# First attention stage: stacking loads in two halves behind the landings of the maxima, and zeros, later loads and three scatters put behind such landings too

## The chip, the core and the metric

The kernel runs on one core of a Trainium2 chip. The metric is the device time of one execution in microseconds (us), taken as the median of several runs.

## What is computed

The reference is a transformer of two layers over 8 batches of 512 rows of 128 numbers, in float32. Each layer is an attention with residual and then a mixture of experts with residual. The change touches the first attention alone:

```python
q = (x @ Wq.T + bq)...; k = (x @ Wk.T + bk)...; v = (x @ Wv.T + bv)...   # 16 heads of 8
a1 = softmax(einsum('bhnd,bhmd->bhnm', q1, k1) * scale)                 # heads 0..7
a2 = softmax(einsum('bhnd,bhmd->bhnm', q2, k2) * scale)                 # heads 8..15
out = concatenate([x1 - lv * x2, x2]) @ Wp.T + bp                       # x1 = a1 v1, x2 = a2 v2
...
x = x + L0_attn(layernorm(x)); x = x + L0_ffn(layernorm(x))             # 8 experts, top 2, capacity 1280
x = x + L1_attn(layernorm(x)); x = x + L1_ffn(layernorm(x))             # 8 experts, top 4, and a shared one
```

## The kernel before

One list of work units, made by `schedule()`, sets the order on all engines: each engine's program walks the list and emits what is its own. In the first attention a batch `b` (0 to 7) has four groups `Gr = 4b + g`, each of four of the 16 heads, and a group has four key blocks `kb`. The place `at = 4g + kb` runs from 0 to 15 in a batch. At each place TensorE (PE) makes four score tiles for the row maxima, two groups ahead (`scores`, L1125, reduced on VectorE by L1733), four transposed score tiles for the exponentials of the present group (`exp`, L1145, taken by ScalarE at L1482), and the products with the values (`pv`, L1154). `beside` and `behind` say which smaller units stand at each place.

The maxima of a group go a long way before its exponentials can start, since they must stand in two extra rows of the stacked queries:

- `parts` (GpSimd, L2258) splits the 16 maxima into a high and a low part when the last of them is reduced,
- `shift` turns them on PE (L1133), ScalarE copies them (L1476), and SyncE (SP) writes them to memory, 16 KB (L1025, `dm<-xT`),
- `land` (GpSimd, L2270, `all_r<-dm`, two transfers of 8 KB) waits for that write and brings them into `qst`,
- the first `exp` of the group waits for both landings (semaphore `a_ms`).

In what follows "the write" of a group is its `dm<-xT`, and "the landing" of a group is that of its two `all_r<-dm`. By their place in the batch the groups are called 4b, 4b+1, 4b+2 and 4b+3. `land(4b+1)`, `land(4b+2)`, `land(4b+3)` and `land(4b+4)` stand at the places 2, 6, 10 and 14.

The other traffic of this stage:

- `stack` (GpSimd, L2249): the queries and keys of the next batch, about 2.1 MB in eight transfers of 256 or 288 KB, at the places 0, 1, 2, 2, 3, 3, 4, 5 (four of queries, then four of keys). All land on one semaphore, and they wait until the last exponential tile of batch b-1 is made.
- `q_rows` and `k_rows` (SP, L1004 to L1018): queries and keys of batch b+2 to memory, five transfers of 256 KB, near the places 14 and 15.
- `clear` (SP, L1032): zeros into the expert row buffer `rows_in`, 1 MB at each of the places 9 and 13.
- `late` (SP, L965): 14 loads of inputs and later weights, at the places with `kb` 2 and 3 of batches 0 to 2.
- `scatter` (GpSimd, L2319): rows of batch b-2 to their experts, two indirect transfers per tile of 128 rows, at the places 8, 10, 12, 14, and in the last batch at 7, 8, 9, 10.

In the last batch `weights` and `rows` (GpSimd, L2349 and L2334) follow at the places 11 to 15: gathers for the first passes of the expert stage, whose first PE instruction is L1216.

Of the kernel before, what the change touches and what calls it, by code (L numbers as in the profile page):

```python
# [15 lines left out]
NB = 8  # L16
# [33 lines left out]
NG = 4 * NB  # L50
# [76 lines left out]
def schedule():  # L127
# [85 lines left out]
    def behind(b, at):  # L213
# [9 lines left out]
        if b + 1 < NB:  # L223
            for m, when in enumerate((0, 1, 2, 2, 3, 3, 4, 5)):
                if when == at:
                    add("stack", b + 1, m)
# [24 lines left out]
        if b > 1:  # L251
            if at == 6:
                add("rows_at", p - 1)
            for t, when in enumerate((7, 8, 9, 10) if b == NB - 1 else (8, 10, 12, 14)):
                if at == when:
                    add("scatter", p - 1, t)
# [37 lines left out]
    for Gr in range(NG):  # L294
        b, g = Gr // 4, Gr % 4
        for kb in range(4):
# [26 lines left out]
            if kb in (2, 3) and g and 2 * (3 * b + g - 1) + kb - 2 < LATE:  # L323
                add("late", 2 * (3 * b + g - 1) + kb - 2)
    for j in order_of(NG - 1):
# [270 lines left out]
def program(nc, T, out):  # L596
# [198 lines left out]
    def misc_free(*use):  # L795
# [78 lines left out]
    a_zq, a_st0 = Load(nc, "a_zq"), Load(nc, "a_st_first")  # L874
    a_dq, a_dk, a_dm, a_st, a_ones, a_ms = (
        [Load(nc, f"a_{n}{i}") for i in range(2)] for n in ("dq", "dk", "dm", "st", "ones", "ms"))
    a_eo = [Load(nc, f"a_eo{i}") for i in range(NEO)]
# [32 lines left out]
    def stacked(Gr):  # L910

        b = Gr // 4
        return a_st0.at(8) if Gr == 0 else a_st[b % 2].at(8 * (b // 2 + 1))

# [48 lines left out]
    def sync_program():  # L963
# [11 lines left out]

        def late(n):

            if n in (0, 3, 4, 5, 6):
                b = 3 if n == 0 else n + 1
# [19 lines left out]
        def q_rows(b):  # L999
            i = b % 2  # L1000
            if b >= 2:
                SP.wait_ge(*stacked(4 * b - 5))
            SP.wait_ge(*s_hi.at("q", b))
# [4 lines left out]
        def k_rows(b):  # L1008
            i = b % 2
            if b == 0:  # L1010
                return
            if b >= 2:
                SP.wait_ge(*stacked(4 * b - 5))
            SP.wait_ge(*s_hi.at("k", b))
# [12 lines left out]
        def clear(b, half):  # L1027
            SP.wait_ge(*s_id.at("zrow"))
            h = list_of(b)
            at = 512 * (b - EARLY * h)  # L1030
# [1129 lines left out]
    def pool_program():  # L2160
# [70 lines left out]
        def stack(b, m):  # L2231
            i, part, m = b % 2, m // 8, m % 8
            a, n = m // 2 % 2, m % 2
            sem, pairs = (a_st0, slice(0, 2)) if b == 0 and part == 0 else (a_st[i], slice(0 if b else 2, 8))
            if b >= 2:
                POOL.wait_ge(*st_done(b - 2))
            else:
                POOL.wait_ge(*s_za.at(b))
                POOL.wait_ge(*s_zp.at(b))
# [211 lines left out]
```

## Time and profile before

| | us |
|---|---|
| median of 3 runs (1603.36 to 1607.33) | 1603.77 |
| the profiled execution | 1593.27 |
| its span | 1591.9 |
| first attention, from the span's start to the first L1216 | 501.93 |
| PE busy over the span | 1488.6 |

Times below are counted from the start of the span. In a list of waits a row says which engine and line waited for which, the total in us, how often, and the longest. In a timeline a row gives start, length, engine, line and operation, and in brackets the idle time before it with what ended it; neighbours of one kind are merged ("x3"), and a merged row's length runs from the first to the last of them.

### The profile page before, as it was taken

Reading aid. Unit: us, or ns where it says so; the run is one execution under the profiler, and the core shown is the slowest. Engines: PE = TensorE matmul, PEld = TensorE weight load, DVE = VectorE, ACT = ScalarE, POOL = GpSimd, SP = SyncE. Lnnn points to the kernel's source line nnn. Section 1 sums busy time; section 2 is a strip of 40 time slices with the busy share of each in tenths; the row PEclk is TensorE's granted clock in tenths of the full one; section 3 lists DMA queues with packets and bytes.
Section 4 is the critical chain, followed back from the end, with each engine's and each line's share of the span. In section 5 each row is a group of like instructions: output and inputs, shape, how many; then the busy total and the mean of one; then the engine's idle time right before and its main releaser. Section 6 shows DMA issues by size and latency. Waiting matters only on the chain.

```text
span 1591.9 us, 26780 instructions
## 1 busy us (share of the span) xinstructions
PE 1488.6 (94%) x8976; PEld 885.9 (56%) x8976; DVE 1085.2 (68%) x3464; ACT 952.4 (60%) x2490; POOL 757.7 (48%) x1250
## 2 busy tenths in 40 slices
PE   4898899899998999999999999999999999998999
PEld 2333333333334999886556565656555565655566
DVE  5887888898893577544766767676776777573433
ACT  4576677777775433444776657575776757573221
POOL 7313354454435776563554646363554534342332
PEclk7798999999999999999999999999999999998999
DMA  7546845674515666872000000000000000020321
GB/s 154 67 126 112 137 125 104 105 133 114 89 36 173 186 196 199 274 219 71 6 10 1 15 2 15 1 15 1 8 8 2 14 1 2 1 54 1 92 68 54
DMA packets 76029, 118.95 MB, mean 75 GB/s; under 512 B 18795, under 2 KB 39533, under 8 KB 75885
## 3 DMA queue, kind: packets, MB, share of 16 engines
q0 software_dynamic: 33952, 67.69, 20.3%
q1 hardware_dynamic: 41504, 48.76, 10.7%
q8 instruction: 73, 1.20, 0.3%
q10 hardware_dynamic: 436, 0.79, 0.1%
q14 instruction: 64, 0.52, 0.1%
HBM read 77.84 MB, written 39.45 MB: 74 GB/s over the span
## 4 chain that ended last, share of the span: by engine, by line
PE 60%; DVE 14%; ACT 9%; DMA 9%; POOL 4%; issue 3%; ACTq 0%; POOLq 0%; DVEq 0%
PE bank L1344 6%; ACT ar L1572 6%; PE pS L1311 5%; DMA dm<-xT 5%; PE bank L1324 4%; DVE mx L1733 4%; PE bank L1353 4%; PE bank L1154 4%; PE pS L1125 3%; PE pS L1230 3%; PE bank L1244 3%; PE pS L1231 3%; PE bank L1281 3%; PE bank L1296 3%; DMA all_r<-dm 3%
## 5 line engine op out<-in xcount | busy, mean ns | idle before, releaser
L2373 POOL TENSOR_SCALAR ar<-ar,rd 128x512 f32<-128x512 f32 (+3 forms) x512 | 263.9, 535 | 309.6 <-DVE rd L2105 309.4
L1572 ACT ACTIVATE ar<-ar,nm 128x512 f32<-128x512 f32 (+3 forms) x512 | 285.0, 558 | 165.5 <-DVE nm L2096 165.2
L1733 DVE TENSOR_REDUCE mx<-pS 128x1 f32<-128x512 f32 x512 | 323.1, 682 | 59.9 <-PE pS L1125 59.7
L2096 DVE CUSTOM_DVE_ANT_0 ar<-pS,maskf 128x512 f32<-128x512 f32 (+3 forms) x512 | 228.3, 483 | 17.1 <-PE pS L1311 15.2
L1482 ACT ACTIVATE ar<-bank 128x512 f32<-128x512 f32 x342 | 195.9, 597 | 71.3 <-PE bank L1145 63.9
L1125 PE MATMUL pS<-all_r 64*128 64x512 f32 x512 | 214.2, 492 | 5.9 <-DVE mx L1733 4.1
L1324 PE MATMUL bank<-identr,all_r 128*128 128x128 f32 x1280 | 200.4, 287 | 11.6 <-ACT ar L1582 6.9
L1324 PEld LDWEIGHTS bank<-identr,all_r 128*128 128x128 f32 x1280 | 132.8, 142 | 111.8 <-issue 79.0
L1125 PEld LDWEIGHTS pS<-all_r 64*128 64x128 f32 x512 | 91.7, 196 | 151.6 <-DVE mx L1733 144.8
L1311 PE MATMUL pS<-ar 64*128 64x512 f32 (+3 forms) x1024 | 173.3, 457 | 0.0
L1145 PE MATMUL bank<-all_r 64*128 64x512 f32 x342 | 149.1, 472 | 18.0 <-DMA all_r<-dm 17.2
L1344 PE MATMUL bank<-ar 128*64 128x512 f32 (+3 forms) x1024 | 152.5, 440 | 0.6 <-ACT ar L1582 0.6
L1154 PE MATMUL bank<-ar 128*32 128x512 f32 x1024 | 144.5, 635 | 0.0
L1582 ACT COPY ar<-bank 128x512 f32<-128x512 f32 (+3 forms) x256 | 106.1, 415 | 50.6 <-PE bank L1324 50.6
L1957 DVE TENSOR_TENSOR ar<-pS,ar 128x256 f32<-128x256 f32 (+1 forms) x184 | 67.5, 380 | 96.1 <-ACT ar L1521 95.2
L2112 DVE COPY ar<-bank 128x512 f32<-128x512 f32 (+3 forms) x256 | 123.0, 481 | 11.5 <-PE bank L1324 11.4
L2105 DVE RECIPROCAL rd<-den 128x2 f32<-128x2 f32 x256 | 41.8, 163 | 121.9 <-ACT ar L1572 118.4
L1482 ACT ACTIVATE ar<-pS 128x512 f32<-128x512 f32 x170 | 101.6, 598 | 33.9 <-PE pS L1145 32.7
L1311 PEld LDWEIGHTS pS<-ar 64*128 64x128 f32 x1024 | 88.4, 186 | 56.5 <-issue 31.1
L1521 ACT ACTIVATE ar<-pS 128x256 f32<-128x256 f32 (+1 forms) x184 | 64.5, 351 | 76.3 <-PE pS L1231 75.1
L1344 PEld LDWEIGHTS bank<-ar 128*64 128x64 f32 x1024 | 68.3, 137 | 74.0 <-issue 59.3
L2270 POOL DMA_DIRECT2D all_r<-dm x64 | 38.7, 610 | 148.2 <-DMA dm<-xT 147.9
(285 smaller groups left out, 2782.9 us busy)
## 6 DMA issues: line engine op xcount, KB each, us to landing
rows_in<-zrow SPq DMA_DIRECT2D x16, 1024.0 KB, 4.3
ar<-gd SPq DMA_DIRECT2D x16, 512.0 KB, 6.5
all_r<-dk POOLq DMA_DIRECT2D x28, 256.0 KB, 6.7
dk<-xT SPq DMA_DIRECT2D x21, 256.0 KB, 3.0
dq<-xT SPq DMA_DIRECT2D x16, 256.0 KB, 2.8
rows_out<-ar SPq DMA_DIRECT2D x32, 128.0 KB, 2.0
all_r<-dq POOLq DMA_DIRECT2D x14, 288.0 KB, 6.6
all_r<-dq POOLq DMA_DIRECT2D x14, 256.0 KB, 4.5
```

What stands on the lines that cost most here:

```text
L1125: M.matmul(bS[n % 3], qst[b % 2][rows, i, 128 * qb:128 * qb + 128], kst[b % 2][rows, i, :], start=True, stop=True).then_inc(*s_sc.inc(Gr, c))
L1145: M.matmul(bST[n % 3], kst[b % 2][rows, i, 128 * kb:128 * kb + 128], qst[b % 2][rows, i, :], start=True, stop=True).then_inc(*s_st.inc(Gr, ...
L1154: M.matmul(bO[32 * j:32 * j + 32, :], vst[b % 2][:, kb, 4 * g + j, :], pt[s_pv.no[Gr, kb, j] % NPT], start=(kb == 0), stop=(kb == 3)).then ...
L1311: M.matmul(pS[s][:, 512 * a:512 * a + w], yT[i][0][head, 128 * qb:128 * qb + 128], yT[i][1][head, 0:w], start=True, stop=True).then_inc(*s ...
L1324: ins = M.transpose(tbank[a][:, at_:at_ + 128].bitcast(F32R), pr_r[pi][:, 128 * t:128 * t + 128], identr[:, :])
L1344: ins = M.matmul(bank[2][64 * a:64 * a + 64, 128 * kb:512], v1[b % 2][:, kb, 64 * h:64 * h + 64], w, start=(kb == 0), stop=(kb == 3))
L1482: S.activation(pt[n % NPT], bST[n % 3], ACT.Exp, scale=QK_SCALE).then_inc(*s_ex.inc(Gr, kb, j))
L1572: S.activation(p, p, ACT.Exp, bias=nm1[:, c:c + 1], scale=-1.0, accum_out=den1[:, c:c + 1]).then_inc(*s_e1.inc(u, a))
L1733: V.tensor_reduce(mx[Gr % 2][:, col:col + 1], bS[n % 3], AX.X, ALU.max, negate=True).then_inc(*s_mx.inc(Gr, c))
L2096: V.tensor_tensor_reduce(pr_[pi][:, 0:w], pS[u % 2][:, 512 * a:512 * a + w], maskf[:, 512 - w:512], -0.125, 3e38, ALU.add, ALU.min, accum_ ...
L2112: V.tensor_copy(pT4[i][:, 3 - qb:4, w:w + 128], tbank[1][:, 0:w].rearrange("p (t n) -> p t n", n=128)).then_inc(*s_td.inc(u, 1))
L2373: G.tensor_scalar(p, p, rd1[:, c + a:c + a + 1], 1.0, ALU.mult, ALU.mult).then_inc(*s_p1.inc(u, a))
```

## The change

- `stack` of a batch beyond the first becomes sixteen transfers of half the size. Part 0 (head pairs 0 to 3, which groups g = 0 and 1 use) has its queries at place 2 and its keys at place 3; part 1 (pairs 4 to 7) has them at 6 and 10. At 2, 6 and 10 they stand right behind that place's `land`. Part 1 has a semaphore of its own, `a_st_late`, and each part waits only for the exponential tiles of the groups that used its half of the buffer. `q_rows` and `k_rows` wait for both parts.
- `late` waits for the landing of group Gr+1, and `clear` for that of group 4b+3 (first half) or 4b+4 (second half; never beyond the last).
- In the last batch the scatters stand at 7, 10, 10, 10 instead of 7, 8, 9, 10.

```diff
-            for m, when in enumerate((0, 1, 2, 2, 3, 3, 4, 5)):
+            for m, when in enumerate((2, 2, 2, 2, 3, 3, 3, 3, 6, 6, 6, 6, 10, 10, 10, 10)):
                 if when == at:
                     add("stack", b + 1, m)
...
-            for t, when in enumerate((7, 8, 9, 10) if b == NB - 1 else (8, 10, 12, 14)):
+            for t, when in enumerate((7, 10, 10, 10) if b == NB - 1 else (8, 10, 12, 14)):
...
-                add("late", 2 * (3 * b + g - 1) + kb - 2)
+                add("late", 2 * (3 * b + g - 1) + kb - 2, Gr)
...
     def stacked(Gr):
         b = Gr // 4
+        if b and Gr % 4 >= 2:
+            return a_st_late[b % 2].at(8 * ((b + 1) // 2))
         return a_st0.at(8) if Gr == 0 else a_st[b % 2].at(8 * (b // 2 + 1))
...
-        def late(n):
-
+        def behind_land(Gr):
+
+            SP.wait_ge(*a_ms[Gr % 2].at(2 * (Gr // 2 + 1)))
+
+        def late(n, Gr):
+
+            behind_land(Gr + 1)
...
         def q_rows(b):
             if b >= 2:
+                SP.wait_ge(*stacked(4 * b - 7))
                 SP.wait_ge(*stacked(4 * b - 5))
...
         def clear(b, half):
             SP.wait_ge(*s_id.at("zrow"))
+            behind_land(min(4 * b + 3 + half, NG - 1))
...
         def stack(b, m):
             i, part, m = b % 2, m // 8, m % 8
-            sem, pairs = (a_st0, slice(0, 2)) if b == 0 and part == 0 else (a_st[i], slice(0 if b else 2, 8))
+            if b:
+                sem, pairs = ((a_st, a_st_late)[part][i], slice(4 * part, 4 * part + 4))
+            else:
+                sem, pairs = (a_st[0], slice(2, 8)) if part else (a_st0, slice(0, 2))
             if b >= 2:
-                POOL.wait_ge(*st_done(b - 2))
+                POOL.wait_ge(*s_st.at(4 * b - 7 + 2 * part, 3, 3))
```

The order on GpSimd in a middle batch, from a batch's second to its third `land`. `all_r<-dm` is `land`, `all_r<-dq` and `all_r<-dk` are the stacking of queries and keys, `mp<-mx` is `parts`, `ln_` is a layer norm. Before:

```order
L2249 DMA all_r<-dq 16x8x512
L2249 DMA all_r<-dq 18x8x512
L2270 DMA all_r<-dm 2x8x128 x2
L2249 DMA all_r<-dq 16x8x512
L2249 DMA all_r<-dq 18x8x512
L2210 TENSOR_SCALAR ln_ve<-ln_mv 128x4
...
L2258 CAST mp<-mx 128x4x4
...
L2249 DMA all_r<-dk 16x8x512 x3
...
L2249 DMA all_r<-dk 16x8x512
L2270 DMA all_r<-dm 2x8x128 x2
```

The same place now:

```order
L2283 DMA all_r<-dm 2x8x128 x2
L2262 DMA all_r<-dq 16x4x512
L2262 DMA all_r<-dq 18x4x512
L2262 DMA all_r<-dq 16x4x512
L2262 DMA all_r<-dq 18x4x512
L2220 TENSOR_SCALAR ln_ve<-ln_mv 128x4
...
L2271 CAST mp<-mx 128x4x4
...
L2262 DMA all_r<-dk 16x4x512 x4
...
L2283 DMA all_r<-dm 2x8x128 x2
```

Nothing stands ahead of the first `land` of the piece any more, and between it and the next one only half the bytes; the other half follows behind the next two.

The order on SP in batch 1, from the write of group 7 to the write of group 9, with the semaphores waited for. Before:

```order
L1025 DMA dm<-xT 32x128 [waits a_ms1,misc_by_act]
L1032 DMA rows_in<-zrow 128x4x512
L965 DMA wo<-in_wo 128x1024
L965 DMA gw<-in_gw 128x768
L1025 DMA dm<-xT 32x128 [waits a_ms0,misc_by_act]
L1032 DMA rows_in<-zrow 128x4x512
L1004 DMA dq<-xT 16x8x512 [waits qk_high,a_st1]
```

Now:

```order
L1034 DMA dm<-xT 32x128 [waits a_ms1,misc_by_act]
L1042 DMA rows_in<-zrow 128x4x512 [waits a_ms1]
L967 DMA wo<-in_wo 128x1024
L967 DMA gw<-in_gw 128x768
L1034 DMA dm<-xT 32x128 [waits misc_by_act]
L1042 DMA rows_in<-zrow 128x4x512 [waits a_ms0]
L1012 DMA dq<-xT 16x8x512 [waits qk_high,a_st_late1,a_st1]
```

The order on SP is the same; the zeros, and what is queued behind them, start only when the maxima just written have landed.

The order on GpSimd in the last batch, where `rows_in<-xs` is `scatter` and `ar<-in_wx`, `ar<-rows_in` are the gathers of the expert stage. Now:

```order
L2332 DMA rows_in<-xs,sidx 24576x128 x2
L2283 DMA all_r<-dm 2x8x128 x2
L2332 DMA rows_in<-xs,sidx 24576x128 x6
L2362 DMA ar<-in_wx,widx 128x1536
L2347 DMA ar<-rows_in,ridx 128x128 x2
```

Before, six of these eight scatters stood ahead of that last `land` and two behind it; now two stand ahead and six behind.

## Rows read from the trace of the kernel before

**Rows 1.** Page, chain that ended last: shares of the span by line

```profile
PE bank L1344 6%; ACT ar L1572 6%; PE pS L1311 5%; DMA dm<-xT 5%; PE bank L1324 4%; DVE mx L1733 4%; PE bank L1353 4%; PE bank L1154 4%; PE pS L1125 3%; PE pS L1230 3%; PE bank L1244 3%; PE pS L1231 3%; PE bank L1281 3%; PE bank L1296 3%; DMA all_r<-dm 3%
```

**Rows 2.** Waits between 45 and 505 us: total us, times, longest

```profile
PE bank L1145 <- DMA all_r<-dm: 17.2, 10, 3.7
PE pS L1145 <- DMA all_r<-dm: 10.6, 4, 4.8
...
POOL all_r L2270 <- DMA dm<-xT: 147.9, 29, 9.5
```

**Rows 3.** Windows, batches 1 to 6: length; busy PE, PEld, DVE, ACT, POOL; PEclk, DMA share, GB/s

```profile
98.84:159.21 60.37, 53.36 (x322) 21.18 (x316) 47.28 (x96) 42.37 (x87) 15.48 (x33) 0.92 0.67 132
159.21:216.35 57.14, 51.72 (x324) 21.67 (x320) 49.44 (x113) 42.04 (x88) 24.69 (x52) 0.97 0.64 121
216.35:270.82 54.47, 50.67 (x326) 21.41 (x320) 48.73 (x112) 41.92 (x88) 26.94 (x54) 1.00 0.62 116
270.82:327.87 57.05, 51.65 (x327) 21.53 (x320) 48.79 (x112) 42.28 (x88) 26.93 (x54) 0.97 0.60 110
327.87:382.68 54.81, 50.77 (x327) 21.43 (x320) 48.74 (x112) 41.92 (x88) 26.96 (x54) 1.00 0.66 115
382.68:438.59 55.91, 51.08 (x322) 21.39 (x316) 47.78 (x104) 40.41 (x83) 23.93 (x49) 0.97 0.58 112
```

**Rows 4.** The same waits in batches 3 and 5

```profile
PE pS L1145 <- DMA all_r<-dm: 1.7, 1, 1.7
...
PE bank L1145 <- DMA all_r<-dm: 1.9, 2, 1.3
```

**Rows 5.** DMA between 286 and 307 us: queues (packets, MB), then issues to landing

```profile
q0 software_dynamic: 1542, 1.97, 88.2%
q1 hardware_dynamic: 91, 0.03, 6.7%
...
dm<-xT SPq DMA_DIRECT2D x1, 16.0 KB, 8.2
```

**Rows 6.** DMA between 315 and 319 us, issues to landing

```profile
rows_in<-zrow SPq DMA_DIRECT2D x1, 1024.0 KB, 4.2
...
dm<-xT SPq DMA_DIRECT2D x1, 16.0 KB, 1.4
```

**Rows 7.** Timelines of GpSimd and PE, groups 17 and 18

```profile
290.51 1.15 POOL L2270 DMA_DIRECT2D all_r<-dm  x2 [6.05 <-DMA dm<-xT]
291.63 1.18 POOL L2249 DMA_DIRECT2D all_r<-dq  x2
...
295.32 1.71 POOL L2249 DMA_DIRECT2D all_r<-dk  x3
...
306.69 0.61 POOL L2270 DMA_DIRECT2D all_r<-dm  x1 [6.12 <-DMA dm<-xT]
...
309.60 0.50 PE L1145 MATMUL bank<-all_r 64*128 64x512 f32 x1 [3.14 <-DMA all_r<-dm]
```

**Rows 8.** Timelines of SP and PE, groups 7 and 9 (batch 1)

```profile
145.12 0.32 SPq L1025 DMA_DIRECT2D dm<-xT  x1
...
153.41 0.66 PE L1145 MATMUL bank<-all_r 64*128 64x512 f32 x1 [1.12 <-DMA all_r<-dm]
...
168.93 1.16 SPq L1016 DMA_DIRECT2D dk<-xT  x2
...
172.69 17.39 SPq L1025 DMA_DIRECT2D dm<-xT  x2
...
183.57 0.49 PE L1145 MATMUL bank<-all_r 64*128 64x512 f32 x1 [2.23 <-DMA all_r<-dm]
```

**Rows 9.** Timelines of GpSimd, SP and PE at the end of the last batch

```profile
475.12 1.14 POOL L2319 DMA_INDIRECT rows_in<-xs,sidx  x1 [0.52 <-issue]
...
476.94 1.00 SPq L1032 DMA_DIRECT2D rows_in<-zrow  x2
...
482.94 1.32 POOL L2270 DMA_DIRECT2D all_r<-dm  x2
...
487.80 0.79 PE L1145 MATMUL bank<-all_r 64*128 64x512 f32 x1 [3.74 <-DMA all_r<-dm]
...
488.98 0.95 POOL L2334 DMA_INDIRECT ar<-rows_in,ridx  x1 [0.76 <-DMA rows_in<-xs,sidx]
...
501.93 0.34 PE L1216 MATMUL bank<-identr,all_r 128*128 128x128 f32 x2 [0.77 <-ACT oT L1488]
```

More of the change, by code:

```diff
@@ L874, in program @@
     a_zq, a_st0 = Load(nc, "a_zq"), Load(nc, "a_st_first")
-    a_dq, a_dk, a_dm, a_st, a_ones, a_ms = (
-        [Load(nc, f"a_{n}{i}") for i in range(2)] for n in ("dq", "dk", "dm", "st", "ones", "ms"))
+    a_dq, a_dk, a_dm, a_st, a_st_late, a_ones, a_ms = (
+        [Load(nc, f"a_{n}{i}") for i in range(2)] for n in ("dq", "dk", "dm", "st", "st_late", "ones", "ms"))
     a_eo = [Load(nc, f"a_eo{i}") for i in range(NEO)]
@@ L1012, in k_rows @@
             if b >= 2:
+                SP.wait_ge(*stacked(4 * b - 7))
                 SP.wait_ge(*stacked(4 * b - 5))
```

## The prediction

> **What bounds the kernel now.** I read the chain of waits first. It is a mixed chain: PE leads it, but two transfers of a few KB, the write of the maxima (`dm<-xT`, 5% of the span) and their landing (`all_r<-dm`, 3%), hold 8% of 1591.9 us, though both exist in the first attention alone [rows 1]. The list of waits for that stage says what of this costs PE anything: 14 waits of L1145 for the landing, 17.2 + 10.6 = 27.8 us [rows 2]. GpSimd waits far more for the write, 147.9 us [rows 2], but that is idle time of an engine with nothing else to do there; only the 27.8 us stand on the path.
>
> The windows, cut at the write of each batch's first group, give the price of these waits with all that they drag along. Six batches with the same work take from 54.47 to 60.37 us [rows 3]. Batches 3 and 5 have a granted clock of 1.00 (2.4 GHz) throughout and waits of 1.7 and 1.9 us [rows 3, 4]; less these they take 54.47 - 1.7 = 52.8 and 54.81 - 1.9 = 52.9 us. So a batch without such waits takes 52.85 us. The four others have a mean clock of 0.92 to 0.97, since after a wait PE is granted the lower level (1.2 GHz) for a while: right behind the 2.23 us before 183.57 [rows 8], as behind the other longer waits. VectorE is busy 48.7 of the 54.5 us of batch 3 [rows 3], so a clean batch of 52.85 still leaves it 4 us; it is the next bound, not yet this one.
>
> **Why the landing is late.** Group 18 shows it. Its write is issued at 298.2 and needs 8.2 us, in a stretch in which queue q0 (GpSimd's, nearly all of it stacking) moves 1.97 MB and SP's q1 only 0.03 MB [rows 5]. The write of the next group, with nothing beside it, needs 1.4 us [rows 6]. Then come about 0.3 us until GpSimd issues `land`, 0.6 us to the second of its two transfers [rows 7] and about 2.0 us to its landing: 309.60 - 306.69 = 2.9 us in all [rows 7]. PE would have started at 309.60 - 3.14 = 306.5, so the write may take 306.5 - 2.9 - 298.2 = 5.4 us before anyone waits.
>
> **The change part by part.**
>
> *Stacking of part 0 (places 2 and 3).* Ahead of group 18's write GpSimd issues two whole query transfers (at 291.63) and three of keys (from 295.32) and one more of keys behind it: 0.54 + 1.0 MB [rows 7]. In the two halves it is four half queries and four half keys, 0.54 + 0.5 MB, and the queries start with the landing of group 17, which itself comes earlier. The rate in that stretch is 1.97 MB between about 290 and the write's landing at 306.4, 120 KB/us [rows 5]; I allow 110 to 140. Half the keys, 0.5 MB from 295.3, drain in 3.6 to 4.5 us, by 299 to 300. The write issued at 298.2 then lands in 1.4 us at best and, with the remaining drain ahead of it, in about 3: at most 300 + 1.4 - 298.2 = 3.2 us, against 5.4 us that it may take. The wait of the 4b+2 groups goes. That is 7 of the 14 waits (batches 0 to 6), 17.1 of their 27.8 us.
>
> *Nothing ahead of land(4b+1).* Group 9's write, at 172.69, stands behind two query stacks, 768 KB of keys written by SP from 168.93 and two late loads, and PE waits 2.23 us [rows 8]. Two query stacks (0.54 MB, some 4 us at the rate above) leave. What comes instead is 1 MB of zeros, 4.2 us alone [rows 6], which until now are issued before the landing of group 4b+4 and now after it, some 5 us later but still 8 us before the write of 4b+1; they and the query and key writes are then in one row. PE would start at 183.57 - 2.23 = 181.3, 8.65 us after the write [rows 8], so this write may take 5.7 us. I expect 2 to 4 us, and no wait.
>
> *Late loads and zeros behind a landing.* Group 7's wait, 1.12 us at 153.41, is of this kind: zeros and two weight loads of 0.9 MB go out right behind it and compete with its landing [rows 8]. Waiting for the landing removes it. What is queued behind these waits on SP is the next write (a whole group later, some 11 us) and `q_rows`, whose data come after place 14's landing anyway. Cost nothing; if the landing of 4b+4 were 2 us later than now, `q_rows` and `k_rows` would move by as much, and nobody reads them for a quarter of a batch.
>
> *More issues on GpSimd.* 8 more transfers in each of 7 batches, 56 x 0.59 us (1.18 us for two, [rows 7]) = 33 us of GpSimd time. GpSimd is busy 27 of 54 us [rows 3] and idles before nearly every `land` [rows 2]. Delay for `parts`: at place 10 four key stacks (2.4 us) stand ahead of a scatter and of `parts(4b+4)`; 1 to 2 us of this is cover. Bound: 0 to 1 us a batch. I take 0.
>
> *Part 1 (places 6 and 10).* 1.05 MB between landings that never waited except group 7's. The write of 4b+3 comes some 8 us behind the queries of place 6, which need 4 to 5 us. I take 0.
>
> *The last batch.* Group 31's write takes its 2 us, yet `land` is issued only at 482.94, because GpSimd works off six scatters of about 1.3 us from 475.12 on; PE waits 3.74 us [rows 9]. With two scatters ahead, `land` is issued near 479, and the wait goes. In return the last scatter is issued about 1 us later, near 487, the 2 MB of zeros move from 476.94 to behind the landing, about 482, and so lie beside the scatters. The first row gather waited 0.76 us for a scatter and stands at 488.98 [rows 9]; it may now stand near 491. The expert stage would begin 3.7 us and a little earlier than 501.93, near 497. From 491, two gathers at 1.26 us and 3 us to land end at 496.5. There is hardly any cover left, and I charge 1 us (0 to 3).
>
> **The sum.** Batches 1 to 6: 60.37 + 57.14 + 54.47 + 57.05 + 54.81 + 55.91 - 6 x 52.85 = 339.75 - 317.1 = 22.6 us. Their waits are 18.8 us of this; the rest, 3.8 us over six spells at the lower clock, is 0.65 us a spell. Batch 0 has what 27.8 leaves over these 18.8 and the last batch's 3.7, 5.3 us, the longest of 4.8 among it [rows 2]; with one spell 6.0. The last batch gives 3.7 + 0.65 - 1 = 3.4. All of it is 32.0 us. I keep 1.5 us back for remainders of the kind that the landing of group 17 still shows. **Forecast gain: 30.5 us**, span 1561.4. The profiled execution (1593.27) is 10.5 us under the median of the runs, and nothing says that these waits differ between them, so the gain is taken off the median: 1603.8 - 30.5 = 1573.3.
>
> **A rule on the queues.** The row on group 18 shows 16 KB on q1 needing 8.2 us while q0 drains [rows 5], against 1.4 us alone [rows 6]. The Trainium skill (DMA: Bandwidth & Descriptors, "Queues, rings and completion order") says that each DMA engine takes turns between the queues at packet granularity, so that a short transfer on one queue would wait for about one packet of the other on each engine, and not for its backlog. By that rule the moved stacks would not be what delays the write. The trace does not bear this out here, with its 8.2 us.
>
> **Rivals.**
>
> *A write that half the stacks still catch (0.17).* Against the drain above stands that the four half keys are issued in the same 2 to 3 us before the write as the three whole ones are now, and the first half of the transfers may be all that matters. Then the seven 4b+2 waits stay at about two thirds: 17.1 us of waits and 5 spells of 0.65 make 20, two thirds of it 14, and the gain is 30.5 - 14 = 16.5: 1587.
>
> *Own queue, not the stacks (0.08).* The write is slow for another reason than the stacks' backlog, as if the two queues took turns fairly. Then of all the terms only the last batch's (3.4) and group 7's (1.1 + 0.65) stay: gain 5, 1599. The rule above is named beside this one. Against it: every slow write has stacks or 1 MB and more on its own queue around it, and the others take 1.4 us.
>
> *Slower: collisions three times a batch (0.09).* The halves and the freed zeros now go out at the same moments, behind the landings of 4b+2, 4b+3 and 4b+4. If a half transfer held the DMA engines as long as a whole one, the writes of 4b+3 and 4b+1 would meet the 8.2 us that 4b+2 meets now. Write plus 2.9 is 11.1 us. Group 7 may take 153.41 - 1.12 - 145.12 = 7.2 us, so 3.9 us of wait; group 9 may take 8.65, so 2.45. With two spells of 0.65 this is 7.7 us a batch, for 7 batches 54 us, while the 4b+2 waits (20 us) stay as well: 30.5 - 20 - 54 = 43 us slower, 1647. It decides from 30.5/7 = 4.4 us a batch on, or 1.5 us if the 4b+2 waits stay. The Trainium skill (same page, "Rules for kernel authors") asks to coalesce small transfers, with a fixed cost of about 2 us each; these are 128 KB, the trace shows whole ones of 256 KB issued three in 1.71 us [rows 7] and so overlapping, and no run so far has halves.
>
> *VectorE takes it over (0.04).* If a batch without waits were bound by VectorE at more than 52.85, the gain shrinks; two batches at full clock show 52.85 reached, and at 54 it would be 30.5 - 7 = 23.5: 1580.
>
> **Numbers.** The forecast has 0.62, with a range of its own from 1567 (all 34.5 us and 2 us of shorter clean batches) to 1583. The range of 8 in 10 reaches to the first rival: 1567 to 1590. About 0.3%, or 4.8 us, is what a measurement of this kernel can tell from no change: faster 0.84 (forecast, first and last rival, and a little of the second), within 0.3% 0.08, slower 0.08.
>
> **What would show it.** In the changed profile: waits of L1145 for `all_r<-dm` under 5 us in sum; writes of 4b+2 landing in 2 to 4 us instead of 6 to 8, those of 4b+1 in 2 to 4; batches of 53 us with a granted clock of 1.00; the first L1216 near 471. Wrong would be: writes of 4b+3 or 4b+4 above 4 us, `parts` behind stacks with PE waiting for L1133, or PE waiting for the first row gathers behind 471.

## The result, and the profile after

Ten executions of the changed kernel have a median of 1555.69 us (1554.51 to 1570.25), ten of the kernel before 1600.74 (1596.04 to 1607.33). The medians lie 45 us apart. The ratio is that of the means, 0.9738 with a 95% interval of 0.9707 to 0.9769, about 42 us, since three of the ten executions after took over 1562 us. The profiled execution took 1554.04 us (span 1552.8), against 1593.27 (1591.9) for the one of before. The forecast was 1573.3 us with a range from 1567 to 1590, so the direction and the place were right and the kernel came out 18 us faster than forecast, outside the range.

The shares by engine in the chain of waits of the changed kernel:

```profile
PE 63%; DVE 21%; ACT 9%; issue 3%; POOL 2%; DMA 1%; ACTq 0%; POOLq 0%; DVEq 0%
DVE mx L1743 8%; PE bank L1354 6%; ACT ar L1582 6%; PE pS L1321 5%; PE bank L1334 4%; PE bank L1164 4%; PE pS L1135 4%; PE bank L1363 4%; PE bank L1254 4%; PE pS L1240 4%; PE pS L1241 3%; PE bank L1291 3%; PE bank L1306 3%; PE bank L1402 3%; PE bank L1155 2%
```

The two transfers of the maxima, 5% and 3% of the chain before [rows 1], are gone from it. In their place stands VectorE's reduction of the scores (`mx`, L1743, 4% before). Before, DMA had 9% and VectorE 14%:

```profile
PE 60%; DVE 14%; ACT 9%; DMA 9%; POOL 4%; issue 3%; ACTq 0%; POOLq 0%; DVEq 0%
```

The longest waits of PE between 45 and 470 us, changed kernel (total us, times, longest), answer to [rows 2]:

```profile
PE bank L1105 <- DVE att L1754: 2.9, 5, 0.6
PE bank L1094 <- DVE att L1762: 2.5, 7, 0.5
PE pS L1135 <- DVE mx L1743: 2.0, 6, 0.6
```

L1155, which was L1145, waits for no landing at all: 27.8 us have become none. What remains are waits of half a microsecond for VectorE.

The windows of batches 1 to 6, in the columns of [rows 3]:

```profile
93.09:144.70 51.61, 50.10 (x321) 20.79 (x316) 47.49 (x97) 41.84 (x87) 19.68 (x41) 1.00 0.67 154
144.70:197.43 52.73, 50.60 (x327) 21.32 (x320) 48.70 (x112) 41.91 (x88) 28.86 (x60) 1.00 0.56 132
197.43:250.20 52.77, 50.63 (x327) 21.32 (x320) 48.70 (x112) 41.92 (x88) 31.16 (x62) 1.00 0.53 120
250.20:302.92 52.72, 50.59 (x325) 21.33 (x320) 48.70 (x112) 41.92 (x88) 31.20 (x62) 1.00 0.50 119
302.92:355.68 52.76, 50.66 (x327) 21.31 (x320) 48.71 (x112) 41.95 (x88) 31.17 (x62) 1.00 0.50 119
355.68:408.21 52.53, 50.02 (x321) 21.05 (x316) 47.69 (x104) 40.41 (x83) 28.06 (x57) 1.00 0.53 121
```

They take 315.12 us, where they took 339.75, and the granted clock is 1.00 (2.4 GHz) in all six. The four full batches in the middle differ by 0.05 us. GpSimd is busy 31 us of 53 instead of 27, as 8 more issues a batch make it, and PE does not wait for it in these batches.

Group 18 again. The DMA view from 265 to 285 us answers to [rows 5]:

```profile
all_r<-dk POOLq DMA_DIRECT2D x4, 128.0 KB, 3.9
...
dm<-xT SPq DMA_DIRECT2D x1, 16.0 KB, 1.9
```

And the timelines of GpSimd and PE, as in [rows 7]:

```profile
265.42 1.29 POOL L2283 DMA_DIRECT2D all_r<-dm  x2 [3.22 <-DMA dm<-xT]
266.68 2.23 POOL L2262 DMA_DIRECT2D all_r<-dq  x4
...
272.92 2.16 POOL L2262 DMA_DIRECT2D all_r<-dk  x4
...
279.51 1.23 POOL L2283 DMA_DIRECT2D all_r<-dm  x2 [0.30 <-DMA dm<-xT]
...
285.54 0.50 PE L1155 MATMUL bank<-all_r 64*128 64x512 f32 x1
```

The write takes 1.9 us instead of 8.2, GpSimd waits 0.30 us for it instead of 6.12, and the exponentials of PE begin 6.0 us after `land` is issued with no wait in brackets. So a landing now has some 3 us to spare.

The end of the last batch on GpSimd, SP and PE, as in [rows 9]:

```profile
446.40 0.30 SPq L1034 DMA_DIRECT2D dm<-xT  x1
...
448.66 1.28 POOL L2283 DMA_DIRECT2D all_r<-dm  x2 [1.19 <-DMA dm<-xT]
...
462.38 0.95 POOL L2347 DMA_INDIRECT ar<-rows_in,ridx  x1 [3.28 <-DMA rows_in<-xs,sidx]
...
468.56 0.34 PE L1226 MATMUL bank<-identr,all_r 128*128 128x128 f32 x2 [0.77 <-ACT oT L1498]
```

`land` follows its write at once, and the 3.74 us of PE are gone. The row gather now waits 3.28 us for a scatter (0.76 before), and PE does not wait for the rows of the first gathers: its only wait for gathered rows, 1.2 us, stands at 666.7 us, deep in the expert stage, where the kernel before waited 0.6 us in two.

**Where the time went.** Stages in us, cut at the first matmul of the expert stage (L1226, L1216 before). "Before, again" is a second trace of the unchanged kernel (e4 below), near its median.

| trace | start to the first write of batch 1 | batches 1 to 6 | last batch | first attention ends at | the rest | span |
|---|---|---|---|---|---|---|
| before | 98.84 | 339.75 | 63.3 | 501.9 | 1090.0 | 1591.9 |
| before, again | 99.37 | 345.09 | 66.5 | 510.9 | 1088.5 | 1599.4 |
| changed | 93.09 | 315.12 | 60.35 | 468.6 | 1084.2 | 1552.8 |
| changed, again (e9) | 93.08 | 315.19 | 70.3 | 478.5 | 1087.9 | 1566.4 |
| changed, again (e13) | 93.12 | 315.09 | 60.34 | 468.6 | 1090.2 | 1558.7 |

Of the 39.1 us between the profiled pair, 33.4 lie in the first attention and 5.7 behind it. Two more traces of the changed kernel (e9 and e13 below) have the same batches 1 to 6, but behind the first attention e13 takes 6.0 us more than the first and e9 3.7. Near its median the kernel before needs 9.0 us more in the first attention than in the trace on which the sum was made.

### The profile page after: what moved, and what is told of

It reads as the page before. It is cut to its first block, busy times and chain, and to the rows that moved or that the text cites. A ratio compares the mean times of both kernels' runs of the same rounds, so it can differ in the third digit from the quotient of the medians.

```text
span 1552.8 us, 26827 instructions
## 1 busy us (share of the span) xinstructions
PE 1477.4 (95%) x8976; PEld 881.8 (57%) x8976; DVE 1083.1 (70%) x3464; ACT 951.0 (61%) x2490; POOL 784.6 (51%) x1306
## 4 chain that ended last, share of the span: by engine, by line
PE 63%; DVE 21%; ACT 9%; issue 3%; POOL 2%; DMA 1%; ACTq 0%; POOLq 0%; DVEq 0%
DVE mx L1743 8%; PE bank L1354 6%; ACT ar L1582 6%; PE pS L1321 5%; PE bank L1334 4%; PE bank L1164 4%; PE pS L1135 4%; PE bank L1363 4%; PE bank L1254 4%; PE pS L1240 4%; PE pS L1241 3%; PE bank L1291 3%; PE bank L1306 3%; PE bank L1402 3%; PE bank L1155 2%
## 5 line engine op out<-in xcount | busy, mean ns | idle before, releaser
L1743 DVE TENSOR_REDUCE mx<-pS 128x1 f32<-128x512 f32 x512 | 322.3, 682 | 30.3 <-PE pS L1135 30.3
L1155 PE MATMUL bank<-all_r 64*128 64x512 f32 x342 | 147.0, 466 | 0.9 <-ACT ar L1492 0.7
L1164 PE MATMUL bank<-ar 128*32 128x512 f32 x1024 | 139.6, 615 | 0.0
L1592 ACT COPY ar<-bank 128x512 f32<-128x512 f32 (+3 forms) x256 | 106.1, 415 | 50.6 <-PE bank L1334 50.6
L1582 ACT ACTIVATION_READ_ACCUMULATOR ar<-ar,nm 128x1 f32 x512 | 96.9, 189 | 0.0
```

Source lines behind the costliest of these rows:

```text
L1155: M.matmul(bST[n % 3], kst[b % 2][rows, i, 128 * kb:128 * kb + 128], qst[b % 2][rows, i, :], start=True, stop=True).then_inc(*s_st.inc(Gr, ...
L1164: M.matmul(bO[32 * j:32 * j + 32, :], vst[b % 2][:, kb, 4 * g + j, :], pt[s_pv.no[Gr, kb, j] % NPT], start=(kb == 0), stop=(kb == 3)).then ...
L1582: S.activation(p, p, ACT.Exp, bias=nm1[:, c:c + 1], scale=-1.0, accum_out=den1[:, c:c + 1]).then_inc(*s_e1.inc(u, a))
L1743: V.tensor_reduce(mx[Gr % 2][:, col:col + 1], bS[n % 3], AX.X, ALU.max, negate=True).then_inc(*s_mx.inc(Gr, c))
```

## The experiments

The control executions of the unchanged and of the changed kernel (e4, e9, e13) stand with the runs that they belong to.

**e1: the stacks alone.** In the changed kernel without the waits of SP and with the old places of the scatters:

```diff
         def late(n, Gr):
-            behind_land(Gr + 1)
         def clear(b, half):
-            behind_land(min(4 * b + 3 + half, NG - 1))
-            for t, when in enumerate((7, 10, 10, 10) if b == NB - 1 else (8, 10, 12, 14)):
+            for t, when in enumerate((7, 8, 9, 10) if b == NB - 1 else (8, 10, 12, 14)):
```

> Only the stacking part of the change: sixteen half transfers at the places 2, 3, 6 and 10; late loads, zeros and the last batch's scatters stand as before. Theory (stacking traffic delays the writes of groups 4b+1 and 4b+2): those waits go, 17.1 + 5.9 us, with some 8 spells at the lower clock of 0.65 us, 28 us, so a ratio near 0.982; the waits of groups 7 and 31 stay, 1.1 and 3.7 us. Rival (SP's own traffic ahead of the writes of 4b+1 and beside the landings matters as much): the 4b+1 waits stay, about 20 us, 0.987. Rival of the queues that take turns fairly: no gain, 1.00.

Measured: 1570.62 us, ratio 0.9817 (0.9776 to 0.9858). Its trace still waits 10.1 us for landings, in groups 3, 6, 7, 19, 23 and 31. Of the seven groups 4b+2 group 6 alone waits, 0.37 us: its write takes 1.7 us, but 6.0 us pass from `land` to the last landing, with loads of SP behind the write. The writes of the seven take 1.4 to 3.0 us. Group 7, in the timelines of SP and PE:

```profile
134.65 0.32 SPq L1033 DMA_DIRECT2D dm<-xT  x1
135.01 0.43 SPq L1040 DMA_DIRECT2D rows_in<-zrow  x1
135.48 0.51 SPq L967 DMA_DIRECT2D wo<-in_wo  x1
136.03 1.01 SPq L967 DMA_DIRECT2D gw<-in_gw  x1
...
145.11 0.50 PE L1153 MATMUL bank<-all_r 64*128 64x512 f32 x1 [3.40 <-DMA all_r<-dm]
```

The stacks are most of the gain. The new order also makes group 7 worse (3.40 us, 1.12 before) as long as zeros and loads go out right behind its write.

**e2: the waits of SP alone**, in the kernel before:

```diff
+        def behind_land(Gr):
+            SP.wait_ge(*a_ms[Gr % 2].at(2 * (Gr // 2 + 1)))
-        def late(n):
+        def late(n, Gr):
+            behind_land(Gr + 1)
         def clear(b, half):
+            behind_land(min(4 * b + 3 + half, NG - 1))
```

> Only the waits on SP: late loads and zeros go out behind a landing; stacking and scatters as before. Theory: group 7's wait goes (1.1 us and a spell), and zeros are now closer to the writes of 4b+1, which still have two whole stacks beside them: these waits stay or grow; 0 to 4 us, a ratio of 0.998 to 1.002. Rival (own queue): the 4b+1 waits go too, 0.994.

Measured: 1599.04 us, 0.998 (0.9951 to 1.0009). The waits of groups 5 and 7 are gone, and 29.3 us of others are there (24.7 in the first trace before). The interval includes no change at all.

**e3: the scatters alone**, in the kernel before:

```diff
-            for t, when in enumerate((7, 8, 9, 10) if b == NB - 1 else (8, 10, 12, 14)):
+            for t, when in enumerate((7, 10, 10, 10) if b == NB - 1 else (8, 10, 12, 14)):
```

> Only the last batch's scatters at 7, 10, 10, 10. Theory: group 31's wait of 3.7 us and one or two spells at the lower clock go, 4.5 to 5.5 us, a ratio of 0.997; all other waits as before. Rival (row gathers come too late for the expert stage): 1 to 3 us less.

Measured: 1597.64 us, 0.9977 (0.9948 to 1.0006), which is not clear of no change either. The wait of group 31 falls to 0.78 us.

**e4: the kernel before, again**, on the chip of e1 to e3.

> The kernel before, unchanged, as its own control: ratio 1.000. It shows two things the comparison needs: whether its executions without the long profile have more waits or lower clock than the profiled one (1593.3 against a median near 1600), and how much the waits of a second profile differ from 27.8 us in 14. If 7 us of the 42 us gain are of this kind, its mean clocks spread and its slower runs show lower ones.

Measured: 1600.91 us, 1.001 (0.9981 to 1.0039). Its waits of PE for the landing, and the first and third of its batches 1 to 6 with the sum of the six:

```profile
PE bank L1145 <- DMA all_r<-dm: 18.2, 11, 3.6
PE pS L1145 <- DMA all_r<-dm: 13.9, 5, 4.9
```

```profile
99.37:160.21 60.84, 53.04 (x321) 21.20 (x316) 47.33 (x97) 42.20 (x87) 15.46 (x33) 0.92 0.68 131
...
217.69:274.37 56.68, 51.77 (x327) 21.36 (x320) 48.77 (x112) 42.19 (x88) 26.96 (x54) 0.97 0.59 111
...
sum 345.09, PE 310.57 PEld 128.69 DVE 290.67 ACT 251.08 POOL 144.92; mean PE 51.76 PEld 21.45 DVE 48.45 ACT 41.85 POOL 24.15
```

32.1 us of waits, where the first trace had 27.8, and the third batch, which was at full clock there, has 0.97. The waits differ from execution to execution.

**e5: all eight whole transfers at the places 2 and 3**, with the waits of SP and the scatters of the change:

```diff
-            for m, when in enumerate((0, 1, 2, 2, 3, 3, 4, 5)):
+            for m, when in enumerate((2, 2, 2, 2, 3, 3, 3, 3)):
                 if when == at:
                     add("stack", b + 1, m)
```

> The kernel after, but with the eight whole stacking transfers of before, the queries at place 2 and the keys at place 3, so that all 2.1 MB of a batch stand between land(4b+1) and land(4b+2). It tells moving from halving. Theory (bytes ahead of the write count): 1.0 MB of keys is issued in the 2 to 3 us before the write of 4b+2, which needs 7 to 9 us as before, and the seven 4b+2 waits stay, 17 to 25 us with their spells; the 4b+1 waits, group 7's and group 31's go. Ratio 0.985 to 0.992. Rival (it is enough that nothing stands ahead of the landings, halving adds nothing): 0.974, as the kernel after.

Measured: 1600.29 us, 1.0009 (0.9983 to 1.0035). Nothing is left of the gain. The waits of PE, then the timelines of group 18 on GpSimd and of group 22 on PE:

```profile
PE bank L1149 <- DMA all_r<-dm: 16.7, 4, 5.7
PE pS L1149 <- DMA all_r<-dm: 13.4, 3, 5.2
```

```profile
301.13 2.23 POOL L2253 DMA_DIRECT2D all_r<-dk  x4
...
312.58 0.63 POOL L2274 DMA_DIRECT2D all_r<-dm  x1 [5.15 <-DMA dm<-xT]
...
374.72 0.79 PE L1149 MATMUL bank<-all_r 64*128 64x512 f32 x1 [5.17 <-DMA all_r<-dm]
```

All 30.1 us lie in exactly the seven groups 4b+2, whose writes take 6.7 to 10.5 us; every other wait for a landing is gone. With e1 this gives the time of that write against the bytes of keys issued ahead of it: 0.5 MB 1.4 to 3.0 us, three or four whole transfers (0.77 or 1 MB, before) 6.4 to 8.3, 1 MB 6.7 to 10.5. My expectation had 17 to 25 us for these seven waits and their spells, too little. So moving whole transfers behind the landings gains nothing. But e5 differs from the change in two ways: a transfer is twice as large, and all 2.1 MB of a batch stand ahead of that write, where the change has 1.05 MB there and the rest at the places 6 and 10. Which of the two counts, the size of a transfer or the bytes ahead, no run here separates.

**e6: without the wait of `clear`:**

```diff
         def clear(b, half):
             SP.wait_ge(*s_id.at("zrow"))
-            behind_land(min(4 * b + 3 + half, NG - 1))
```

> The kernel after without the wait of the zeros for a landing. With the stacks alone changed, group 7 waited 3.4 us and groups 3, 19 and 23 0.4 to 1.4 us: 4b+3 groups whose landing has zeros (and in batches 0 and 1 loads) beside it. Theory: those of 3, 19 and 23 come back in part, group 7's in part; 2 to 4 us over the kernel after, and the last batch's zeros compete with land(31) as before for 0 to 1 us. Rival: late loads are all of it, 0 us over the kernel after.

**e7: without the wait of `late`:**

```diff
         def late(n, Gr):
-            behind_land(Gr + 1)
```

> The kernel after without the wait of the late loads. Theory: in batch 1 two weight loads (0.9 MB) are queued behind the waiting zeros on SP anyway, so this wait has little left to hold back but loads at places 6, 7 and 14, 15: 0 to 1.5 us over the kernel after. Rival (late loads, not zeros, were group 7's wait): 4 us over it.

**e8: with the scatters at their old places:**

```diff
-            for t, when in enumerate((7, 10, 10, 10) if b == NB - 1 else (8, 10, 12, 14)):
+            for t, when in enumerate((7, 8, 9, 10) if b == NB - 1 else (8, 10, 12, 14)):
```

> The kernel after with the last batch's scatters at 7, 8, 9, 10 as before. Theory: group 31 waits 3.6 to 3.9 us again and the lower clock lasts longer behind it, with 6 to 10 us over the kernel after (stacks alone left 13.5 us of the first attention, of which groups 3 to 23 explain some 7). Rival (only the wait counts): 3.8 us over it.

Measured, four executions each: e6 1560.75 us, 0.9746 (0.9705 to 0.9787); e7 1565.41, 0.9803 (0.9756 to 0.9851); e8 1563.96, 0.9792 (0.9747 to 0.9836). The three intervals overlap that of the changed kernel. The traces tell more than these times. e6 has waits in groups 3, 19, 23 and 31 of 1.8 us in all. Group 7 waits in neither e6 nor e7, so one of the two waits of SP is enough for it; group 31 keeps 0.8 us in e6 as in e3, where the zeros are free too. e7 has no wait for a landing, its batches 0 to 6 take 363.15 us against 362.20, and its first attention ends at 467.7, no later than in the changed kernel: the wait of `late` alone is worth at most 1 us in this trace. In e8 group 31 waits again, and the first attention ends 5.4 us later (474.0), less than the 6 us at least that I expected:

```profile
456.59 0.79 PE L1155 MATMUL bank<-all_r 64*128 64x512 f32 x1 [2.40 <-DMA all_r<-dm]
```

**e9: the changed kernel, again.**

> The kernel after, unchanged, as control beside the next two: ratio 0.974. A second trace should again have no wait of L1155 for the landing, batches of 52.5 to 52.8 us and the first L1226 near 468; its slower executions, if any, should show lower mean clocks.

Measured: 1555.46 to 1573.68 us in four executions, 0.9756 (0.9678 to 0.9835). The profiled one took 1567.63 with no wait for a landing and the same batches; of the 13.6 us of span between it and the first trace 10.0 lie at the end of the attention. Windows of it there:

```profile
444.00:456.00 12.00, 11.67 (x44) 3.83 (x44) 7.57 (x29) 8.16 (x18) 8.38 (x10) 0.52 0.37 129
456.00:468.00 12.00, 11.74 (x44) 5.09 (x40) 3.12 (x17) 5.71 (x12) 6.95 (x8) 0.50 0.59 197
468.00:480.00 12.00, 10.46 (x35) 2.65 (x33) 0.50 (x4) 5.78 (x11) 8.76 (x16) 0.50 0.59 203
480.00:490.00 10.00, 10.00 (x43) 8.36 (x41) 3.39 (x9) 4.38 (x11) 1.16 (x2) 0.72 0.04 14
```

and of the first trace of the changed kernel:

```profile
444.00:456.00 12.00, 11.69 (x55) 4.75 (x56) 7.77 (x30) 8.80 (x19) 8.44 (x10) 0.72 0.38 130
456.00:468.00 12.00, 10.98 (x60) 3.16 (x57) 3.43 (x18) 9.14 (x19) 6.89 (x8) 1.00 0.62 198
```

From 444 us on PE is granted the lower level (1.2 GHz) in both. In the first it is back at 2.4 GHz within the window, in e9 only after some 41 us, and the first attention ends at 478.5 instead of 468.6.

**e10: the old wait put back by holding the landing.** Ten extra memsets of an unused tile on GpSimd ahead of each `land(4b+2)`:

```diff
         def land(Gr):
...
+            if Gr % 4 == 2 and Gr < 28:
+                for _ in range(10):
+                    G.memset(hold[:, :], 0.0).then_inc(*c_pool.inc())
+                    after()
```

> The kernel after, with ten memsets of an unused tile on GpSimd (5.5 to 7.5 us) ahead of land(4b+2) in batches 0 to 6: the landing is made late without any traffic. It measures the price of a wait alone. In the kernel after the landing of 4b+2 has 3.2 to 4 us to spare, so PE waits 2 to 4 us in each of seven batches, 14 to 28 us. Theory (each wait costs itself and a spell at the lower clock, 0.65 to 1 us): the first attention is longer by the sum of its waits and 5 to 7 us. Rival (waits cost only themselves): longer by just their sum. Rival (VectorE or GpSimd take part of it over): less than their sum.

Measured: 1598.5 us, 0.9965 (0.9931 to 0.9999). Waits of PE, and the windows of batch 0, of batch 1 and of batches 2 to 6 together:

```profile
PE bank L1156 <- DMA all_r<-dm: 12.3, 4, 3.5
PE pS L1156 <- DMA all_r<-dm: 10.7, 3, 3.9
```

```profile
46.20:99.33 53.13, 47.81 (x242) 19.13 (x241) 43.32 (x80) 32.68 (x67) 26.81 (x51) 0.94 0.41 77
99.33:155.34 56.01, 51.04 (x323) 21.09 (x316) 47.56 (x97) 42.33 (x87) 24.84 (x51) 0.97 0.62 142
155.34:443.50 288.16, 261.91 (x1604) 109.44 (x1596) 242.82 (x548) 210.00 (x431) 176.47 (x353) 0.95 0.48 112
```

Seven waits of 23.0 us lengthen batches 0 to 6 by 397.3 - 362.2 = 35.1 us, 362.2 being what the changed kernel takes. The 12.1 us beyond the waits are 1.7 us a wait, where I expected 5 to 7 us in all, and PE's busy time rises by as much, from 348.2 to 360.8 us, as at a lower clock. In e4 the 23.0 us of waits in batches 1 to 6 cost 345.09 - 315.12 = 30.0 us, 7.0 us beyond over 13 waits, 0.54 each. So the price beside a wait is real and not a constant; e10's waits are longer, 3.3 us each instead of 1.8. Part of its 12.1 us may be the delay of GpSimd's other work, which the run doesn't separate.

**e11: the queries of part 0 at places 0 and 1:**

```diff
-            for m, when in enumerate((2, 2, 2, 2, 3, 3, 3, 3, 6, 6, 6, 6, 10, 10, 10, 10)):
+            for m, when in enumerate((0, 0, 1, 1, 3, 3, 3, 3, 6, 6, 6, 6, 10, 10, 10, 10)):
```

> The kernel after, with the four half query transfers of part 0 at the places 0, 0, 1, 1 instead of 2, so that 0.54 MB stands ahead of the landing of 4b+1 again. Theory: the writes of 4b+1 need 4 to 6 us instead of 1.4 to 3.1, the landings come late in some batches, above all in batches 0 to 2 with their late loads: 0 to 1 us of wait each, 0 to 5 us over the kernel after. Rival (as much as before the change): 5.9 us of waits and their spells, 8 us over it. Rival (no cost, since only 1.0 MB or more ahead counts): 0.

Measured: 1562.47 us, against 1562.16 of e9 beside it; 0.9749 (0.9676 to 0.9823). The writes of 4b+1 take 3.1 to 5.6 us, more than before the move, and PE waits for none: less than the 5.7 us that they may take. Moving the queries alone shows no gain in four executions; it is cover. This run is also the nearest comparison of halves with wholes: in groups 17 and 25 the same 0.54 MB of queries go out around the write, and it takes 4.0 and 4.2 us instead of 5.8 and 6.1 before, though half of them now go out just behind it.

**e12: PE kept busy at the thin end.** 32 spare score matmuls, whose result nobody reads, beside the exponentials of groups 30 and 31:

```diff
+                if Gr >= NG - 2:
+                    PE.wait_ge(*s_mx.at(*s_mx.marks[-1]))
+                    M.matmul(bS[1 + a], kst[...], qst[...], start=True, stop=True)
```

> The kernel after, with one more score matmul of the same operands into a score bank that is free by then behind each of the 32 exponential tiles of the last two groups; nobody reads it. Theory: in these groups PE has no scores of later groups left and falls to the lower clock near 444 us, for 7 us or for 41 us, which parts its executions into some near 1555 and others near 1565 to 1573. With more matmuls PE keeps the higher clock, all executions lie near 1553 to 1556, and the mean clock of every one is 0.98 or more. Rival (the clock falls for another reason): executions near 1570 remain. Rival (PE is short there): all executions 5 us or more slower than 1555.

**e13: the changed kernel, again**, beside e12.

> The kernel after once more on the same chip, as the direct comparison for the run before it: ratio to the kernel before 0.974, executions in two clusters, near 1555 with a mean clock of 0.98 or more and near 1563 to 1573 with 0.970 to 0.977.

**e14: 24 spare matmuls, from the third key block of group 30 on**, with the condition changed to `if 4 * Gr + kb >= 4 * (NG - 2) + 2`.

> As the kernel with a spare score matmul behind each exponential tile, but only from the third key block of group 30 on: 24 instead of 32. The 32 cost 2.7 us, since the first of them waited for the last maxima at 444.3 us (first L1230 at 471.5 instead of 468.6). Theory: this wait goes, the clock may fall once near 444 us as before but cannot stay low for 41 us; the first attention ends near 468.6 in every execution, no execution lies near 1570, and the median is 1555 or a little less, against 1556 to 1562 of the kernel after. Rival (the spell of 41 us is not a matter of PE's work): executions near 1566 to 1570 stay.

Measured: e12 1560.81 us (1556.03 to 1563.73), 0.975 (0.9715 to 0.9784); e13 1556.53 (1554.10 to 1569.65), 0.9733 (0.9695 to 0.9772); e14 1560.82 (1557.42 to 1563.08), 0.9731 (0.9704 to 0.9759). In the trace of e12 the clock stays at 1.00 from 434 to 490 us, but the spare work, which needs a free score bank, makes PE wait for VectorE's last reductions, and the expert stage begins 2.9 us later than in the first trace after:

```profile
444.25 0.50 PE L1159 MATMUL pS<-all_r 64*128 64x512 f32 x1 [2.68 <-DVE mx L1747]
...
471.48 0.34 PE L1230 MATMUL bank<-identr,all_r 128*128 128x128 f32 x2 [0.77 <-ACT oT L1502]
```

In e14 that wait is gone but the lower level lasted about 14 us, and the stage began at 474.57. Neither is faster than the changed kernel at the median. Five of 20 executions of the changed kernel took over 1567 us, none of these 10 did. With a chance of exactly one in four each that happens in 6 of 100 cases by luck, and one in four is itself counted from only 20. That the spare work removes the long executions is suggested, and not shown.

## Why the prediction was off

**What held.** The group 4b+2, the core of the sum, did what its working said: a write of at most 3.2 us was forecast for group 18, and it took 1.9; the seven waits went. Group 7 and group 31 lost theirs, by the edits named for them (e2 and e1 for the one, e3 and e8 for all but 0.8 us of the other). The zeros and the more issues of GpSimd cost nothing. The 1 us charged for the first row gathers was not needed, as PE waits for none of them. The first matmul of the expert stage was forecast near 471 and came at 468.56.

Term by term, in the profiled pair: batches 1 to 6 give 24.6 us (forecast 22.6, with 52.85 us for every clean batch; the four in the middle take 52.7 to 52.8, but batch 1 51.6 and batch 6 52.5, as they have less work, which the prediction took for the same), batch 0 gives 98.84 - 93.09 = 5.75 (6.0), the last batch 63.3 - 60.35 = 3.0 (3.4, after the 1 us charged; so the wait and its spell were sized too high). In all 33.4 us against 32.0, of which 1.5 were kept back for remainders that didn't come.

**The step that failed** is the last of the sum: "The profiled execution (1593.27) is 10.5 us under the median of the runs, and nothing says that these waits differ between them, so the gain is taken off the median". They do differ. e4, whose execution took 1600.73 us, has 32.1 us of waits instead of 27.8 and ends its first attention 9.0 us later, at 510.9; e2 and e3, whose stacks are those of before, end it at 511.8 and 511.2 with 29.3 and 29.7 us of waits. Of e4's 9.0 us, 5.9 lie before the last batch, where the waits and the spells behind them are, and 3.1 in the last batch, where group 31 waits no longer than in the first trace but the mean clock is 0.90 instead of 0.95. From e4 to the changed kernel the first attention is 42.4 us shorter, where the forecast had 30.5. So a gain read from a trace below the median was too small for the median. That a trace near the median gains more is shown; that all of the distance is made of what the change removes is not.

The 17.6 us between 1573.3 and 1555.69 are, in order: 3.0 for a median of three that lay above that of ten (1603.77 and 1600.74); 5.8 for this step (the profiled execution lay 7.5 us under the median before and 1.65 after); 2.9 for the first attention (33.4 - 30.5); 5.9 for what came outside it (5.7 in the span, the rest around it). No one of them alone is the miss; this step and what came outside the first attention are of one size. The lower edge of the range, 1567, rests on "all 34.5 us", for which the prediction has no sum; its 32.0 and the 1 us charged make 33.0.

**A term put at nothing.** Behind the first attention the forecast had no change and gave no reason, and the pair shows 5.7 us. The other traces speak for a difference between executions and not for an effect of the change: this part took 1090.0 and 1088.5 us before, and 1084.2, 1087.9 and 1090.2 in the three traces of the changed kernel. The pair's 5.7 us are 1.9 in the expert stage, which e9 has 1.7 us longer than before; 1.5 at a stretch of lower clock near 741 us before, of a kind that e6 alone has again; and 2.4 in the tail, with these windows before and after:

```profile
1444.20:1592.00 147.80, 139.58 (x660) 90.07 (x655) 52.41 (x117) 34.43 (x56) 42.73 (x38) 0.97 0.24 58
```

```profile
1407.40:1552.80 145.40, 136.32 (x660) 88.40 (x655) 52.24 (x117) 34.43 (x56) 42.74 (x38) 0.99 0.24 59
```

It is the same work at another clock. The unchanged kernel has 147.8 and 147.7 us there, the changed one 145.4, 145.4 and 148.9, and e5, no faster than before, 145.5. What decides it stays open.

**The rivals.** "A write that half the stacks still catch" did not happen, with 1.4 to 3.0 us for the writes. "VectorE takes it over" did not either: it is busy 48.7 of 52.7 us, and PE 50.6, so both are now near a batch's length. "Own queue, not the stacks" is refuted by e1 and e5: with SP's issues as before and the stacks halved the 4b+2 waits go, but for 0.37 us (e1), and with SP's issues as in the changed kernel and the stacks whole, at the places 2 and 3, they come back (e5). By the turn-taking of the Trainium skill (DMA: Bandwidth & Descriptors, "Queues, rings and completion order") the write would not depend on the stacks' backlog. Here it took 1.4 to 3.0 us behind 1.05 MB of half stacks and 6.7 to 10.5 behind 2.1 MB of whole ones, so it does depend on what stands on the other queue. The slower rival, collisions three times a batch, needed a half transfer to hold the queues as long as a whole one; the writes of 4b+3 take 1.4 to 2.0 us and those of 4b+1 1.4 to 3.1. The DMA issues of the pages, whole transfers before, whole ones in e5 and halves in the changed kernel (KB each, median us to landing):

```profile
all_r<-dk POOLq DMA_DIRECT2D x28, 256.0 KB, 6.7
```

```profile
all_r<-dk POOLq DMA_DIRECT2D x28, 256.0 KB, 9.5
```

```profile
all_r<-dk POOLq DMA_DIRECT2D x56, 128.0 KB, 3.9
```

The halves take less than half as long as the whole ones of e5, which also have twice the bytes beside them. The Trainium skill (same page, "Rules for kernel authors") asks to coalesce small transfers; here e5 with the whole ones gives 1.0009, and the halves over four places 0.9738.

**How the parts add up.** Alone, the stacks give 0.0183 of the time, the waits of SP 0.002 and the scatters 0.0023; together 0.0262. The sum of the single ones, 0.0226, is within their intervals, and the two small ones are not clear of nothing. e1's trace has 10.1 us of waits where all parts together leave none, and group 7's has grown from 1.1 to 3.4 us: this suggests that the small parts are worth more behind the large one, which the times alone do not show.

## What to carry to other kernels

A small transfer that an engine will wait for should find few bytes issued just ahead of it on any queue: split the bulk behind it and spread the pieces behind several landings, rather than move whole pieces behind one. Where the profiled execution lies under the median, look in a second trace at whether the difference is made of the very waits that the change removes, before taking the gain off the median. Before a difference elsewhere in the kernel is given a cause, a second trace of the changed kernel should show it too. Where a stage ends thin, an engine may sit at its lower clock for tens of microseconds in some executions, so quote a spread with a median.

## What the runs showed that I had not expected

- 16 KB on SP's queue take 1.4 us alone, up to 3.0 behind 0.5 MB of keys in halves and up to 10.5 behind 1 MB in whole transfers, with queries ahead of both in the same measure: twice the bytes in transfers of twice the size, more than three times the time.
- The granted clock stayed at 1.2 GHz for some 41 us in e9 while PE was busy 10.5 to 11.7 of each 12 us, and the first attention ended 10 us later; the same program in another execution was back at 2.4 GHz within 12 us. Other kernels have such stretches too: 41 us in e11 (1567.02 us) and e10, 24 in e6 (1567.59), 14 in e4, and none in e7 and e5. From the first write of the last batch to the expert stage it is 58.3 us without one (e7 and e5), 60.35 with 7 us (changed kernel), and 70.3 to 70.4 with 41 us (e9, e10, e11). This batch in e7 and in e11:

```profile
409.38:467.69 58.31, 52.88 (x326) 20.64 (x320) 43.81 (x131) 44.87 (x90) 26.19 (x46) 1.00 0.26 85
```

```profile
408.06:478.45 70.39, 66.13 (x327) 24.18 (x320) 43.79 (x131) 45.48 (x90) 34.94 (x61) 0.76 0.31 106
```

  Most of the 20 executions of the changed kernel took near 1555 us and five over 1567, and these traces show what the longer ones may have. Spare work on PE (e12, e14) did not better the median; what sets the stretch off is open.
- The cost of a wait beyond its own length was 0.54 us in e4 and 1.7 us in e10, so a single price for it, as the sum had with 0.65, fits only waits like those that it was read from.
